# Layer 1 in groups of 512 tokens: the next group's combining, norm, keys, queries and ffn between the score steps of the last, and the causal mask added in PSUM

### Which function is being tuned?

```python
x = L0_attn_x                                # (8, 2048, 1024), one batch row per core
xn = _layernorm(x)                           # layer 0
x = x + L0_attn(xn) + L0_moe_ffn(xn)         # 16-head attention; 8 experts, the top 2 of each token
xn = _layernorm(x)                           # layer 1
q, k, v = xn @ Wq, xn @ Wk, xn @ Wv          # 16 query heads, 4 key/value heads, 64 wide
q, k = rope(q), rope(k)                      # cos and sin over pairs of columns
att = where(tril, q @ k.T / 8, -inf)         # causal
y = softmax(att) @ v
x = x + y @ Wo + xn @ ternary(weight).T * alpha + bias
```

### What does the change do?

Layer 1's whole work before a group's scores (`group_units`) is now done by groups of four tiles. Only the first group's stands ahead of all scores; that of group t+1 is cut into parts (a unit of eight matmuls into two or four) and laid by weight between the score steps of group t. The ffn of a group is made with its queries, except the last group's; its result, with bias and residual, goes to DRAM from `xt` and is read back for the output projection. `xnT1` holds two groups, the gathered rows two tiles instead of four, and the squares for the query norms two buffers. The bound on the scores uses the keys so far. The tile's transposes are copied by VectorE alone. The mask is now -30000 above the diagonal, added to the score bank by one identity matmul per head on the diagonal steps, and VectorE's multiplication is gone. The four scalings of a finished head become one operation. The diff, cut to its core:

```diff
+LN_PARTS = ("add1", "add2", "stats", "rstd", "shift", "apply")
+
+CUTS = {"proj": 4, "kproj": 4, "ffn": 4, "wo": 4, "v": 2, "ln": 2, "yT": 2}
+WEIGHT = {"proj": 2, "kproj": 2, "ffn": 2, "wo": 2, "v": 2, "add1": 2, "add2": 2, "stats": 2}
+
+
+def group_units(t):
+
+    m = 4 * t
+    units = []
+    for i in range(6):
+        now, last, turn = i < 4, 1 <= i <= 4, i >= 2
+        units += [("add1", m + i, 0)] * now + [("rstd", m + i - 1, 0)] * last
+        units += [("add2", m + i, 0)] * now + [("shift", m + i - 1, 0)] * last
+        units += [("stats", m + i, 0)] * now + [("apply", m + i - 1, 0)] * last
+        units += [("ln", m + i - 2, 0)] * turn
+    fill = [("ffn", mt, dh) for mt in range(m, m + 4) for dh in range(2)] if t < 3 else []
+    v = [("v", mt, 0) for mt in range(m, m + 4)]
+    units += [("kproj", 0, t), ("kproj", 1, t), ("kswap", 0, t), v[0], ("kswap", 1, t), v[1], ("knorm", 0, t),
+              ("proj", t, 0), ("knorm", 1, t), v[2], ("proj", t, 1), ("swap", t, 0), v[3]]
+    for hp in range(2, 8):
+        units += [("proj", t, hp), ("swap", t, hp - 1)] + fill[hp - 2:hp - 1] + [("norm", t, hp - 2)]
+    return units + [("swap", t, 7)] + fill[6:7] + [("norm", t, 6)] + fill[7:8] + [
+        ("norm", t, 7), ("maxT", t, 0), ("bound", t, 0)]
 
 
 def tail_units(tau):
 
-    units = []
-    for mt in range(4 * tau, 4 * tau + 4):
-        units.append(("yT", mt, 0))
-        for dh in range(2):
-            units += [("ffn", mt, dh), ("wo", mt, dh)]
-    return units
-
-
-def k_units(t):
-
-    units = [("kproj", 0, t), ("kproj", 1, t)]
-    units += [("kswap", 0, t), ("knorm", 0, t), ("kswap", 1, t), ("knorm", 1, t)]
-    return units + [("v", mt, 0) for mt in range(4 * t, 4 * t + 4)]
+    return [u for mt in range(4 * tau, 4 * tau + 4) for u in (("yT", mt, 0), ("wo", mt, 0), ("wo", mt, 1))]
+
+
+def merged(a, b):
+
...
 
 def attn1_order():
 
-    order = []
-    for t in range(4):
-        order += [("lnwait", t, 0)] + k_units(t)
-    order += q_units(0)
+
+    order = [("part", u, (0, 1)) for u in group_units(0)]
     for tau in range(4):
-        side = (q_units(tau + 1) if tau < 3 else []) + (tail_units(tau - 1) if tau > 0 else [])
+        side = group_units(tau + 1) if tau < 3 else []
+        if tau in (1, 2):
+            side = merged(side, tail_units(tau - 1))
+        if tau == 3:
+            ffn = [("ffn", mt, dh) for mt in range(12, 16) for dh in range(2)]
+            side = ffn[:4] + merged(tail_units(2), ffn[4:])
+        parts = [(u, (k, CUTS.get(u[0], 1))) for u in side for k in range(CUTS.get(u[0], 1))]
+        weight = [WEIGHT.get(u[0], 1) for u, _ in parts]
         steps = [(hp, kc) for hp in range(8) for kc in range(KCS[tau])]
-        span = len(steps) - 4
-        at = [1 + i * span // len(side) for i in range(len(side))]
+        span = len(steps) - 3
+        at = [sum(weight[:i]) * span // sum(weight) for i in range(len(parts))]
         done = 0
         for i, (hp, kc) in enumerate(steps):
             order.append(("score", tau, (hp, kc)))
-            while done < len(side) and at[done] <= i:
...
+                order.append(("part",) + parts[done])
                 done += 1
             order.append(("value", tau, (hp, kc)))
...
+        SIDE = [u for what, u, k in ORDER1 if what == "part" and k[0] == 0 and u[0] not in LN_PARTS]
...
+                 ("xnT1", [128, DCH * 2 * NT], BF16), ("kT1", [128, 2 * T], BF16), ("vG1", [128, 16 * 260], BF16),
                  ("p1", [128, 2 * 1024], BF16), ("yTm", [128, 2 * D], BF16),
-                 ("sq1", [128, NT], BF16), ("xb", [128, 2 * D], F32), ("ost", [128, 4 * NT], F32),
+                 ("sq1", [128, 2 * NT], BF16), ("xb", [128, 2 * D], F32), ("ost", [128, 4 * NT], F32),
                  ("mx1", [128, 32], F32), ("dg", [8, 16], F32)]
         (wq1, wk1, wv1, wo1, xt, xnb1, rA, rT, xnT1, kT1, vG1, p1, yTm, sq1, xb, ost, mx1, dg, qT1a, qT1b,
-         ytok) = scoped(keep1 + [("qT1a", [128, DCH * NT], BF16), ("qT1b", [128, DCH * NT], BF16),
-                                 ("ytok", [128, 2 * 4 * D], BF16)])[4:]
-        yga, = scoped([(n + "y", s, d) for n, s, d in keep1] + [("yga", [128, 8 * D], F32)])[len(keep1):]
+         ytok, yga) = scoped(keep1 + [("qT1a", [128, DCH * NT], BF16), ("qT1b", [128, DCH * NT], BF16),
+                                      ("ytok", [128, 2 * 4 * D], BF16), ("yga", [128, 4 * D], F32)])[4:]
...
+            for mt in range(MTS + 2):
+                if mt < MTS:
+                    b = mt % 2
+                    if mt >= 2:
+                        e.wait_ge(cb, 2 * (mt - 1))
+                    for k in range(2):
+                        c = k * MTS + mt
+                        e.indirect_dma_start(yga[:, (b * 2 + k) * D:(b * 2 + k + 1) * D], None, y_d[:, :],
+                                             bass.IndirectOffsetOnAxis(ap=slots[:, c:c + 1], axis=0)).then_inc(yg[b], 16)
+                if mt == 5:
+                    load_w(wo1, wo1_d, D, w1o_in)
+                if mt >= 2:
+                    bias_pool(e, mt - 2)
...
+            e.wait_ge(ln_xn, MTS + mt + 1)
             xx = xt[:, (mt % 4) * D:(mt % 4 + 1) * D]
-            e.tensor_tensor(xb[:, b * D:(b + 1) * D], xx, biasb[:, :], ALU.add).then_inc(xb_rdy, 1)
+            e.tensor_tensor(xx, xx, biasb[:, :], ALU.add).then_inc(xb_rdy, 1)
...
-                e.wait_ge(xb_rdy, mt - 3)
-                e.wait_ge(ln_xn, MTS + mt - 3)
+                e.wait_ge(x1_out[b], 16 * (mt // 4))
             else:
                 e.wait_ge(mm1, 32 * NTL)
...
+        def ln1_dve(e, what, mt):
+
+            b = mt % 2
+            xx = xt[:, (mt % 4) * D:(mt % 4 + 1) * D]
+            if what in ("add1", "add2"):
+                k = 0 if what == "add1" else 1
+                if k == 0:
+                    e.wait_ge(xai[mt % 4], 16 * (mt // 4 + 1))
+                    e.wait_ge(yg[b], 32 * (mt // 2 + 1))
+                else:
                     e.wait_ge(cb, 2 * mt + 1)
                 e.scalar_tensor_tensor(xx, yga[:, (b * 2 + k) * D:(b * 2 + k + 1) * D],
                                        g12[:, k * MTS + mt:k * MTS + mt + 1], xx, ALU.mult, ALU.add).then_inc(cb, 1)
...
+            elif what == "stats":
+                e.wait_ge(cb, 2 * mt + 2)
+                ln_stats(e, MTS + mt, xx)
+            elif what == "shift":
+                ln_shift(e, MTS + mt)
+
+        def ln1_act(e, what, mt):
+
+            if what == "rstd":
+                ln_rstd(e, MTS + mt)
+            elif what == "apply":
+                if mt >= 2:
+                    e.wait_ge(sd_mm, side_no[("ln", mt - 2, 0)] + 1)
+                b = mt % 2
+                ln_apply(e, MTS + mt, xt[:, (mt % 4) * D:(mt % 4 + 1) * D], xnb1[:, b * D:(b + 1) * D])
...
-            def side(u):
+            def side(u, k, cuts):
+
                 what, a, c = u
                 g = side_no[u]
                 b = 6 + g % 2
-                if g >= 2:
+                dcs = range(DCH * k // cuts, DCH * (k + 1) // cuts)
+                flags = lambda dc: {"start": dc == 0, "stop": dc == DCH - 1}
+                if k == 0 and g >= 2:
                     e.wait_ge(sd_ev, g - 1)
-                if what in ("proj", "kproj"):
+                if what == "ln":
+                    if k == 0:
+                        e.wait_ge(ln_xn, MTS + a + 1)
+                    for dc in dcs:
+                        ins = e.transpose(bankb[b][:, dc * 128:(dc + 1) * 128],
+                                          xnb1[:, (a % 2) * D + dc * 128:(a % 2) * D + (dc + 1) * 128], identb)
+                elif what in ("proj", "kproj"):
...
+                        w, o, st, t = wk1, a * 128, 256, c
+                        if k == 0:
+                            e.wait_ge(sd_ev, side_no[("ln", 4 * t + 3, 0)] + 1)
+                    if g == side_no[("kproj", 0, 0)]:
+                        e.wait_ge(w1l_in, 16 * 6)
+                    for dc in dcs:
+                        x0 = dc * 2 * NT + (t % 2) * NT
+                        ins = e.matmul(bank[b], w[:, dc * st + o:dc * st + o + 128], xnT1[:, x0:x0 + NT], **flags(dc))
...
+                    e.wait_ge(mk_dv, 2 * (a + 1))
...
                 elif what == "ffn":
-                    for dc in range(DCH):
-                        ins = e.matmul(bank[b], xnT1[:, dc * T + a * 128:dc * T + (a + 1) * 128],
-                                       wtb[:, dc * D + c * NT:dc * D + (c + 1) * NT],
-                                       start=(dc == 0), stop=(dc == DCH - 1))
+                    for dc in dcs:
+                        x0 = dc * 2 * NT + xcol(a)
+                        ins = e.matmul(bank[b], xnT1[:, x0:x0 + 128],
+                                       wtb[:, dc * D + c * NT:dc * D + (c + 1) * NT], **flags(dc))
...
+                        if (a, c) == (0, 0):
+                            e.wait_ge(w1o_in, 32)
...
```

(163 more changed lines are left out.)

151 lines of the change are left out of this document (28 added, 123 removed).

### What does the profiler show before the change?

How to read it: one execution, slowest core, us unless ns; L and a number is a source line. 1 busy time by engine, 2 the same in 40 slices (tenths; PEclk the granted TensorE clock), 3 DMA queues, 4 the chain that set the end, 5 groups by cost and what they waited for, 6 DMA issues and landing times.

```text
span 3110.1 us, 55353 instructions; the slowest of 8 cores (3021.0 to 3110.1 us)
## 1 busy us (share of the span) xinstructions
PE 2468.2 (79%) x19884; PEld 1496.5 (48%) x19884; DVE 735.7 (24%) x1913; ACT 1205.9 (39%) x1741; POOL 855.4 (28%) x846
## 2 busy tenths in 40 slices
PE   1267787878759999999999999999923566878777
PEld 1134444444337666667667567676512223434333
DVE  2312212222100012122121111110056454443122
ACT  2147778777742112112122112122112024456663
POOL 1400000000125555555555555555254000000000
PEclk9878989898659999999999999999956667889778
DMA  9430000000357998593939999511485000101001
GB/s 259 171 54 1 2 1 1 1 1 1 88 139 133 185 171 155 102 189 70 189 66 186 170 184 186 95 29 22 89 236 189 28 1 1 55 1 55 18 25 55
DMA packets 167297, 280.38 MB, mean 90 GB/s; under 512 B 79616, under 2 KB 81920, under 8 KB 167040
## 3 DMA queue, kind: packets, MB, share of 16 engines
q0 software_dynamic: 119824, 169.14, 31.7%
q1 hardware_dynamic: 47216, 107.72, 10.8%
HBM read 853.80 MB, written 69.73 MB: 297 GB/s over the span
## 4 chain that ended last, share of the span: by engine, by line
PE 66%; ACT 12%; DVE 9%; issue 7%; another core or an unknown queue 3%; DMA 2%; DVEq 1%; POOL 0%; ACTq 0%; SPq 0%; POOLq 0%
PE PS L708 21%; PE PS L734 21%; ACT p L518 9%; PE PS L448 4%; PE PS L994 3%; PE PS L496 3%; PE PS L479 3%; PE PS L1024 2%; ACT p L1102 2%; PE PS L1054 2%; PE PS L1076 2%; PE PS L1030 2%; DMA wk<-l0wk 2%; DVE xt L917 2%
## 5 line engine op out<-in xcount | busy, mean ns | idle before, releaser
L753 ACT ACTIVATE hid<-PS 128x256 bf16<-128x256 f32 x736 | 269.2, 384 | 1043.8 <-PE PS L708 801.0
L734 PE MATMUL PS<-ringB,hid 128*128 128x512 bf16 x2944 | 642.2, 379 | 17.2 <-DMA ringB<-l0w,widx 16.6
L635 POOL DMA_INDIRECT ringA<-l0w,widx x368 | 367.4, 998 | 937.2 <-PE PS L468 627.7
L518 ACT ACTIVATE p<-PS,negc 128x1024 bf16<-128x1024 f32 x512 | 549.1, 1112 | 156.7 <-PE PS L479 143.2
L635 POOL DMA_INDIRECT ringB<-l0w,widx x368 | 363.7, 988 | 379.8 <-PE PS L734 200.1
L734 PEld LDWEIGHTS PS<-ringB,hid 128*128 128x128 bf16 x2944 | 286.6, 98 | 364.1 <-issue 26.0
L1102 ACT ACTIVATE p<-PS,negc 128x1024 bf16<-128x1024 f32 (+1 forms) x320 | 306.8, 985 | 261.4 <-PE PS L1054 259.7
L708 PE MATMUL PS<-xgTa,ringA 128*128 128x256 bf16 x3072 | 343.2, 274 | 14.3 <-ACT hid L753 13.2
L708 PEld LDWEIGHTS PS<-xgTa,ringA 128*128 128x128 bf16 x3072 | 301.6, 98 | 54.0 <-issue 15.5
L708 PE MATMUL PS<-xgTb,ringA 128*128 128x256 bf16 x2816 | 312.2, 273 | 2.5 <-ACT hid L753 1.9
L708 PEld LDWEIGHTS PS<-xgTb,ringA 128*128 128x128 bf16 x2816 | 274.5, 98 | 38.2 <-issue 4.3
(11 more groups left out here) (206 smaller groups left out, 1882.4 us busy)
## 6 DMA issues: line engine op xcount, KB each, us to landing
yslots<-yst SPq DMA_DIRECT2D x92, 256.0 KB
xg<-zerob SPq DMA_DIRECT2D x23, 512.0 KB, 12.0
xgt<-xg SPq DMA_DIRECT2D x23, 512.0 KB
xs<-x SPq DMA_DIRECT2D x16, 512.0 KB, 27.0
xa<-xs SPq DMA_DIRECT2D x16, 512.0 KB, 4.5
twf<-l1wt SPq DMA_DIRECT2D x32, 256.0 KB
xt<-xa SPq DMA_DIRECT2D x16, 512.0 KB, 5.7
x<-xb SPq DMA_DIRECT2D x16, 512.0 KB
```

The source lines that it names most:

```text
L518: e.activation(p0[:, pb:pb + 1024], PS[:, pp:pp + 1024], AF.Exp, bias=negc[:, hp % 2:hp % 2 + 1]).then_inc(e_done, 1)
L635: e.indirect_dma_start(block(s, 0, 2048), None, w[:, :], bass.IndirectOffsetOnAxis(ap=widx[:, i:i + 1], axis=0), element_offset=blk * 128 ...
L734: ins = e.matmul(bank[ybank(dh, mt)], hid[:, fc * SL + mt * 128:fc * SL + (mt + 1) * 128], block(s, (fc % 4) * NT, NT), start=(fc == 0), s ...
L753: e.activation(hid[:, f * SL:(f + 1) * SL], bank[f % 4][:, 0:SL], AF.Relu).then_inc(hid_ev, 1)
```

### How long did it take before?

| stretch, us | what runs | TensorE | VectorE | ScalarE | POOL | granted TensorE clock |
|---|---|---|---|---|---|---|
| 2230 to 2300 | end of the experts, first tiles of layer 1 | 26.01 | 27.36 | 8.85 | 26.55 | 0.70 |
| 2300 to 2400 | prefix | 38.41 | 61.19 | 20.35 | 47.83 | 0.65 |
| 2400 to 2490 | end of the prefix, first queries | 50.85 | 39.73 | 6.50 | 4.68 | 0.62 |
| 2540 to 2620 | first and second group of queries | 52.40 | 39.19 | 28.96 | 0.00 | 0.72 |
| 2720 to 2820 | third group | 75.22 | 40.25 | 59.09 | 0.00 | 0.83 |
| 2920 to 3020 | fourth group | 76.69 | 21.05 | 65.16 | 0.00 | 0.77 |
| 3070 to 3110 | last output projections | 32.02 | 16.55 | 0.00 | 0.00 | 0.91 |

### Did it help?

Faster: a run takes 6.0% less time than it did.

The changed kernel takes 2937.09 us, median of four runs (2917.41 to 2996.73), against 3108.82 us before; the ratio is 0.9395, 95% interval 0.937 to 0.9419. The ratio leaves out the executions in which one die ran slower at a lower granted clock, two of these four; the other two took 2917.41 and 2927.86 us. The profiled execution has a span of 2926.1 us on its slowest core, core 5. Core 7, which the rows of before come from, ends at 2911.8 us and is shown here.

What follows compares the result with a forecast made beforehand. From the first exponential to the end, TensorE was taken as the limit, busy about three quarters of the time. A prefix 75 us shorter and steps net 20 us shorter made 95 us less: 3015 us, range 2965 to 3080.

Steps and rivals of the forecast that it cites:

- the first term: Stretch ahead of layer 1's first score: only four of sixteen tiles stay there, 165 us instead of 240, 75 us less.
- the forecast of the prefix: Work ahead of the first score, from the experts' end: norm turns, keys, values, queries, ffn and allowances, 165 us.
- Six turns at 9 us: Ahead of the first score: normed tiles come at about 9 us each, and six such turns are charged.
- Keys, values, queries, norms and ffn were put at 111 us: Ahead of the first score: keys and values 11, queries about 36, rope, norms and links 35, ffn 29 us.
- the forecast of the steps: From first score to end: 56 us more TensorE work against 90 us recovered waits, 15 us stalls; net 20 us less.
- 45 us of moved work: Between score steps: three quarters of 24.7, 20.9 and 15.0 us of work lands on a busy TensorE.
- 29 us of departed ffn: Between score steps: the ffn of four tiles, 64 matmuls of 450 ns, leaves for the prefix.
- 40 us of mask: Diagonal score steps: the mask's 256 matmuls on TensorE cost at most 65 us, taken as 40.
- 90 us of recovered waits: TensorE between steps: mask and zeroing waits about 60 us, half the scaled-head wait, part of the waits for exponentials.
- 15 us of stalls: Between score steps: gathers only two tiles ahead stall VectorE, and behind it TensorE, by some 15 us.
- The way to be slower: Combining and norm on VectorE hold up the short first and second groups, mask costs 65 us: about 3125 us; slower 0.08.
- some 60 us of mask waits: TensorE's waits for VectorE's mask, together with those of the zeroing, about 60 us, counted as recovered.

### Why was the prediction right in direction and wrong in size?

The forecast was 3015 us (2965 to 3080), faster by 95 us in two terms: 75 us from a shorter stretch ahead of the first score, and 20 us net from the steps between. The kernel took 2937 us. On the trace the first term is 141 us (247.8 to 106.5), the second (four groups of queries and the end) 52 us.

**The main cause.** Three quarters of layer 1's combining, norm, keys and values no longer stand ahead of the scores, where TensorE was busy 94.50 of 246 us at a granted clock of 0.61; they run between score steps. With each group's own work put back as a block ahead of its scores, and all else as changed but for the places of the output projection, layer 1 took 767.7 us from the experts' end instead of 665.6: hiding it is worth 102 of the 193 us, 24, 33 and 46 us for the three moved groups. The units' fine cutting together with the mask in the score bank is worth 72 us (738.0 with both undone), and the order of the first group's units 21 us in the prefix (127.7 instead of 106.5). These were undone separately, each beside the rest of the change, so their closeness to 193 us in sum (195) is not a proof that nothing else counts.

**Where the forecast of the prefix failed.** It allowed 165 us for what now stands ahead of the first score, counted from 2260 us; on core 7 it was 93 (2260 to 2353). Two prices in the sum were wrong, by 28 and 33 of the 72 us; the other 11 are the rest of the terms.

The first is that of a normed tile. Six turns at 9 us were put at 54 us, taken from the mean over sixteen tiles. That mean holds three pauses of some 25 us in which the keys and values of four tiles were made: the fifth tile was normed at 2306.1 us, the keys began at 2308.1, and the sixth tile was normed at 2332.1. Between the pauses tiles came mostly 5 to 7 us apart. So the keys and values were charged twice, once in the turns and once in terms of their own. After the change the last of the four tiles was ready for the keys at 2286 us, 26 us on, in an execution whose experts ended 7 us sooner than in the profile of before.

The second is that of the queries and the ffn. Keys, values, queries, norms and ffn were put at 111 us and took 67; of these the queries and the ffn were 65 us and took 32 of TensorE's time (16.8 and 15.1). The 65 are 64 matmuls of each times the mean duration of one, 560 ns for the queries in the old prefix and 450 for the ffn between the old score steps. But the durations of neighbouring matmuls overlap: 102 query matmuls of 561 ns would be 57 us, and their row has TensorE busy for 39.7; with the ffn's row, 75.9 us busy in 256 matmuls, that makes 25 and 19 us for 64, 44 in all. Most of the other 12 us came with the order: interleaved, the matmuls took 409 and 378 ns at a granted clock of 0.93 in those 67 us, and the waits for the squares were gone. With the first group's units put back in the old order that wait was 27.5 us, the matmuls took 564 and 425 ns (25.0 and 16.5 us busy) and the clock of that stretch was 0.64. The Trainium skill, "TensorE: Matmul & The Clock Gate", Part 1, says that the array's clock is gated between 1.2 and 2.4 GHz by how busy TensorE has been. The trace shows the gating, 0.64 and 0.93 of full speed for the same matmuls with and without these waits of up to 3.0 us. The profile's busy share does not show the tie: TensorE counts as busy for 58.13 of 88 us in the one stretch and 45.44 of 67 us in the other, 66 and 68 per cent.

**Where the forecast of the steps failed.** It put 45 us of moved work less 29 us of departed ffn plus 40 us of mask against 90 us of recovered waits, less 15 us of stalls: 56 us more work for TensorE and 75 us less waiting. On core 7, from the first exponential to the end, TensorE's idle time fell by 39 us (149 to 111), and its busy time did not grow but fell by 14 us (460.6 to 446.1). The mask's size was right: its 256 matmuls cost 38.1 us. The stalls were near it, 19.2 us ahead of the transposes of the moved tiles. The waits of the value matmuls and of the zeroing fell by 74.5 us, from 73.3 and 34.6 to 21.0 and 12.4, but the other units laid between the steps brought waits of their own, 8 to 12 us each at the queries, the output projection and the ffn. What the forecast put at nothing is the clock, which went from 0.82 to 0.93 over this stretch: nearly every matmul that had been there before got shorter, the value matmuls from 207 to 198 ns, the ffn from 450 to 385; the output projection alone went the other way, from 391 to 400. In the fourth group, with the same side work, TensorE's busy time fell from 147.03 to 123.48 us though 64 mask matmuls were added, as the granted clock rose from 0.78 to 0.99. With the units left whole it was 142.91 us at 0.83, and the group took 174 us instead of 145. A sum of waits at old durations can't show that.

**What of the mask.** The forecast counted some 60 us of mask waits as recovered by the change in the bank. Put back on VectorE alone, the mask cost only 14 us, since the parts between score and value cover much of its time: with whole units the same move cost 39.8 us (738.0 less 698.2). Undone together, the fine cut and the mask in the bank cost 72 us, not the 47 of the two runs' sum.

**The way to be slower** that the forecast named, combining and norm on two gather buffers holding up the short groups, shows at most in the first group: it grew by 26 us, but with its side work put back ahead of all scores the prefix took 92 us more. The forecast gave no sum for the 3125 us of this case. The second group took the third's norm, keys, values and queries into 135.6 us, as long as before.

### What carries over to other kernels?

Where an engine waits in a serial stretch and is the limit in the next, moving work from one to the other can pay where the second still has idle time between its steps (149 of 610 us of TensorE here): price the move with a run that keeps everything else, and look for more in longer groups (24, 33 and 46 us here). Price a run of matmuls by the busy time of their row, not by count times mean duration (here 44 us, not 65), and see what a mean between two events holds before it is used as the price of one. Count what the granted clock may give back: here the prefix's matmuls (0.64 to 0.93) and the fourth group's (0.83 to 0.99) got shorter when the order or the cut changed and nothing else did. Two edits that work on one wait (here finer parts and an operation moved to TensorE) are to be undone together as well as one by one, or one can look worthless beside the other.

### What did the runs show that was not expected?

A high busy share is not the same as a high clock. With each group's work put back as a block ahead of its scores, the first group's 32 steps have no side work between them. They ran at a granted clock of 0.50, the lower of the two levels (1.2 GHz) throughout, although TensorE counts as busy for 37 of 44 us and no wait of it was longer than 0.8 us; core 7:

```profile
2354.00:2398.00 44.00, 37.40 (x302) 20.64 (x302) 10.71 (x32) 24.57 (x32) 0.00 (x0) 0.50 0.05 18
```

With two groups' work ahead of all scores, the same steps ran at 0.50 too. After the change, with the next group's matmuls between them, TensorE is busy for 72.36 of 108 us at 0.83: a smaller busy share, and the higher clock. So the long matmuls laid between the steps also quicken the short ones of the steps: the value matmuls of this group take 209 ns instead of 246, the mask's 248 instead of 301. In the second and third group, where the output projection's long matmuls stay between the steps, these ran at 0.96 and 0.95 with the blocks too. Over the three groups on core 7 the hiding saves 106 us, and TensorE's busy time falls by 29 of them (326.8 to 297.9); the other 77 us are idle time that is gone.
